# A Fourier-operator kernel: middle layers written out, the input loaded first and split on other engines, the first quad turned beside the lift

**Profile.** How to read it: one execution, slowest core, us unless ns; L and a number is a source line. 1 busy time by engine, 2 the same in 40 slices (tenths; PEclk the granted TensorE clock), 3 DMA queues, 4 the chain that set the end, 5 groups by cost and what they waited for, 6 DMA issues and landing times. The chain is left out here.

```text
span 3356.2 us, 99538 instructions
## 1 busy us (share of the span) xinstructions
PE 2496.2 (74%) x40740; PEld 1842.0 (55%) x40740; DVE 2054.3 (61%) x3430; ACT 1820.2 (54%) x2909; POOL 351.6 (10%) x318
## 2 busy tenths in 40 slices
PE   1887888788788868878887888888446656756665
PEld 0676775377676537667753766774234433443443
DVE  3665666756566676656667665666456566556655
ACT  2564656656565655556565655666224344434445
POOL 3000000200000020000002000000003223322324
PEclk9997988889898889989888998988658667767777
DMA  6455472326537242753623275452100000000000
GB/s 191 94 115 148 96 169 90 46 81 141 133 98 167 80 46 81 171 107 98 161 83 43 81 178 101 140 119 81 33 4 1 8 9 6 3 9 8 1 4 8
DMA packets 615062, 271.20 MB, mean 81 GB/s; under 512 B 441750, under 2 KB 608910, under 8 KB 609294
## 3 DMA queue, kind: packets, MB, share of 16 engines
q1 hardware_dynamic: 614606, 264.63, 33.2%
HBM read 170.78 MB, written 93.80 MB: 79 GB/s over the span
## 5 line engine op out<-in xcount | busy, mean ns | idle before, releaser
L731 PE MATMUL psum<-f_hl,pixT 128*128 128x40 f16 x8192 | 276.8, 187 | 153.5 <-DVE rows L622 72.8
L703 PE MATMUL psum<-act_hl,conv_hl 128*128 128x512 f16 x1536 | 379.6, 383 | 2.3 <-issue 2.3
L605 DVE TENSOR_TENSOR act_hl<-act,act_hl 128x1024 f16<-128x1024 f32 x256 | 313.7, 1225 | 77.0 <-ACT act L449 72.6
L731 PEld LDWEIGHTS psum<-f_hl,pixT 128*128 128x128 f16 x8192 | 253.1, 101 | 185.9 <-issue 90.4
L712 PE MATMUL psum<-ident,act_hl 128*128 128x128 f16 x4096 | 319.5, 232 | 20.1 <-DVE pixT L609 17.0
L622 DVE TENSOR_TENSOR rows<-psum,rows 128x320 f16<-128x320 f32 x512 | 231.0, 486 | 152.9 <-ACT rows L457 151.0
L457 ACT ACTIVATE rows<-psum 128x320 f16<-128x320 f32 x512 | 207.6, 449 | 204.3 <-PE psum L731 199.9
L1317 POOL TENSOR_TENSOR eg_hl<-eg,eg_hl 128x384 f16<-128x384 f32 x256 | 239.9, 938 | 657.7 <-ACT eg_hl L1357 655.5
L449 ACT ACTIVATE act<-psum,bias 128x1024 f32<-128x1024 f32 x256 | 274.4, 1111 | 60.2 <-PE psum L768 60.1
L655 DVE TENSOR_TENSOR v_out<-psum,v_out 128x512 f16<-128x512 f32 x320 | 206.2, 686 | 141.0 <-ACT v_out L497 140.9
L712 PEld LDWEIGHTS psum<-ident,act_hl 128*128 128x128 f16 x4096 | 261.9, 105 | 30.6 <-DVE pixT L609 23.2
(11 more groups left out here) (210 smaller groups left out, 4661.5 us busy)
## 6 DMA issues: line engine op xcount, KB each, us to landing
scratch_dram<-v_out SPq DMA_DIRECT2D x160, 512.0 KB, 4.1
v_rows<-scratch_dram SPq DMA_DIRECT2D x160, 512.0 KB
v_rows<-scratch_dram SPq DMA_DIRECT2D x160, 256.0 KB
mixw<-split_weights_dram SPq DMA_DIRECT2D x64, 240.0 KB, 5.9
mixw<-split_weights_dram SPq DMA_DIRECT2D x64, 160.0 KB, 5.1
act_hl<-in_sw_dram SPq DMA_DIRECT2D x4, 1600.0 KB, 9.0
v_rows<-in_x_dram SPq DMA_DIRECT2D x8, 768.0 KB, 13.1
split_weights_dram<-pixT SPq DMA_DIRECT2D x2, 1600.0 KB, 14.3
```

The lines of the kernel that those rows point to most:

```text
L605: nc.vector.tensor_tensor(act_chunk(1, at), act_whole(n), act_chunk(0, at), ALU.subtract).then_inc(act_low, 1)
L703: last = nc.tensor.matmul(out, weights[a], data[b], start=start and n == 0, stop=stop and n == 2)
L731: last = nc.tensor.matmul(rows_bank(t)[:, TJ * j:TJ * (j + 1)], whole, f1_hl[:, s, :], start=s == 0, stop=s == 1)
```

**Starting point.**

| what | value |
|---|---|
| time, median of 3 runs (lowest to highest) | 3350.79 us (3349.7 to 3356.55) |
| time of the profiled execution; its span | 3358.13 us; 3356.2 us |
| PE busy; mean granted clock | 2496.2 us (74%); 0.84 |
| DVE, ACT, POOL busy | 2054.3, 1820.2, 351.6 us |
| ACT, 128x1024 to float32 (L449), mean of one | 1111 ns |
| DVE subtract 128x1024 (L605), mean of one | 1225 ns |
| copy of a turned part, 128x512: ACT (L453), DVE (L609) | 587, 689 ns |
| store of two split layers (`split_weights`), issue to landing | 14.3 us |

**Task.**

```python
def spectral_conv(x, w):
    x_ft = rfft2(x, norm='ortho')
    out = einsum('bixy,ioxy->boxy', x_ft[:, :, :20, :20], w)
    return irfft2(zero_padded(out), s=(64, 64), norm='ortho')

x = coords @ fc0_w + fc0_b                       # the lift, 3 -> 32 channels
x = transpose(x, (0, 3, 1, 2))
for sw, cw, cb in four_layers:
    x1 = spectral_conv(x, sw)
    x2 = einsum('bchw,oc->bohw', x, cw) + cb
    x = gelu(x1 + x2)
x = transpose(x, (0, 2, 3, 1))
x = gelu(x @ fc1_w + fc1_b)                      # the head
h = (x @ fc2_w + fc2_b)[..., 0]
h = concatenate([h, txt], axis=1)
h = h + attention(layernorm(h))
h = h + experts(layernorm(h))                    # 8 experts, top 2
```

**Patch.** Layers 1 and 2 are written out in Python on every engine, so that PE and ACT read layer weights and bias at their fixed places and DVE's copies of them are gone. The last group is a second copy of the code outside the loop on ACT and DVE (SP had that already; PE keeps its loop of four). The first group's input is issued ahead of the first store. POOL splits only that first input, in four parts, before it waits for the constants, and makes the lift's weights once, in a place of their own. For later groups ACT makes the high quarter and DVE the low quarter of the input after steps 22, 24, 26 and 28 of the head. The turn of the first quad is spread over lift chunks 6 to 13 on PE, its copies behind chunks 7 to 14 on ACT and DVE.

```diff
-        lift_w = v_out[0:XK, 0, 0, :, :].rearrange("p y n -> p (y n)").rearrange("p (s q n) -> p s q n", s=2, q=GQ)
+        lift_w = sb("lift_w", [XK, 2, GQ, 128], F16)
...
+        X_PARTS = 4
+        TURN_AT = 6
+        X_STEPS = (22, 24, 26, 28)
...
# SP
+            load_x(0)
             store_split(0)
...
             for l in range(1, LAYERS):
                 store_split(l)
-                if l == 1:
-                    load_x(0)
...
-                src = split_weights[bass.ds(l, 1), :, :].rearrange("a p (k m o) -> (a p) k m o", k=KYS, o=C)
+                src = split_weights[l, :, :].rearrange("p (k m o) -> p k m o", k=KYS, o=C)
...
-                with sp.Fori(0, LAYERS) as l:
+                for l in range(LAYERS):
                     passes(g, l)
...
# POOL (split_x(g), called for every group, is gone)
+            pool.wait_ge(x_loaded, 48)
+            pool.sem_inc(pool_passed, 1)
+            for part in range(X_PARTS):
+                nc.gpsimd.tensor_copy(x_part(x_half, part), x_part(x_in, part)).then_inc(x_high, 1)
+            pool.wait_ge(x_high, X_PARTS)
+            for part in range(X_PARTS):
+                nc.gpsimd.tensor_tensor(x_part(x_half, part)[64:XK, :], x_part(x_in, part)[64:XK, :], x_part(x_half, part)[64:XK, :], ALU.subtract)\
+                    .then_inc(x_low, 1)
+            pool.wait_ge(x_low, X_PARTS)
+            pool.sem_inc(pool_passed, 1)
             pool.wait_ge(consts_ready, 1)
-            split_x(0)
+            for s in range(2):
+                for q in range(GQ):
+                    nc.gpsimd.tensor_tensor(lift_w[:, s, q, :].rearrange("p (n b) -> p n b", b=QB),
...
# ACT
-            def head(g, part):
+            def head(g, part, next_x):
...
+                    if next_x and n in X_STEPS:
+                        if n == X_STEPS[0]:
+                            act.wait_ge(x_loaded, g * 48 + 96)
+                        at = X_STEPS.index(n)
+                        nc.scalar.activation(x_part(x_half, at), x_part(x_in, at), ACT.Copy).then_inc(x_high, 1)
...
-            with act.Fori(0, GROUPS) as g:
+            def group(g, last=False):
                 act.wait_ge(head_stored, g * (2 * 16) + FIRST)
                 for n in range(CHUNKS):
...
-                act.wait_ge(w_stored[0], 16 * (LAYERS // 2))
-                act.wait_ge(w_stored[1], 16 * (LAYERS // 2))
-                for n in range(0, 8, 2):
-                    copy_turned(first_turn(g, 0, 0), n)
+                    m = n - TURN_AT - 1
+                    if m == 0:
+                        act.wait_ge(w_stored[0], 16 * (LAYERS // 2))
+                        act.wait_ge(w_stored[1], 16 * (LAYERS // 2))
+                    if 0 <= m < 8 and m % 2 == 0:
+                        copy_turned(first_turn(g, 0, 0), m)
                 one_pass(g, 0, 0, None)
                 one_pass(g, 0, 1, (0, 0))
-                with act.Fori(1, LAYERS - 1) as l:
+                for l in range(1, LAYERS - 1):
                     one_pass(g, l, 0, (l - 1, 1))
                     one_pass(g, l, 1, (l, 0))
...
+            with act.Fori(0, GROUPS - 1) as g:
+                group(g)
+            group(GROUPS - 1, last=True)
# DVE (its group() changes as ACT's does)
-            def layer_consts_of(l, half):
-
-                nc.vector.tensor_copy(conv_hl[:, half, :, :], conv_all[:, bass.ds(l, 1), :, :].rearrange("p a s n -> p (a s) n")).then_inc(layer_consts, 1)
-                nc.vector.tensor_copy(bias[:, half:half + 1], bias_all[:, bass.ds(l, 1)]).then_inc(layer_consts, 1)
-
...
+                    if next_x and n in X_STEPS:
+                        at = X_STEPS.index(n)
+                        dve.wait_ge(x_high, g * X_PARTS + X_PARTS + at + 1)
+                        nc.vector.tensor_tensor(x_part(x_half, at)[64:XK, :], x_part(x_in, at)[64:XK, :], x_part(x_half, at)[64:XK, :], ALU.subtract)\
+                            .then_inc(x_low, 1)
...
# PE
-                pe.wait_ge(layer_consts, p * 2 + 2)
...
-                        three(bank(banks + u), [conv_hl[:, half, s, :] for s in range(2)], [act_hl[:, q, at:at + 8, s, :] for s in range(2)], True, False)
+                        three(bank(banks + u), [conv_all[:, l, s, :] for s in range(2)], [act_hl[:, q, at:at + 8, s, :] for s in range(2)], True, False)
...
-                pe.wait_ge(head_copied, g * 2 + FIRST)
-                for n in range(8):
-                    turn_at(g, 0, 0, n)
+                    if n == TURN_AT:
+                        pe.wait_ge(head_copied, g * 2 + FIRST)
+                    if 0 <= n - TURN_AT < 8:
+                        turn_at(g, 0, 0, n - TURN_AT)
...
-                with pe.Fori(1, LAYERS - 1) as l:
+                for l in range(1, LAYERS - 1):
                     one_pass(g, l, 0, (l - 1, 1))
                     one_pass(g, l, 1, (l, 0))
```

More of the change, by code:

```diff
@@ L132, in build_operator @@
         conv_all = sb("conv_all", [128, LAYERS, 2, 128], F16)
-        conv_hl = sb("conv_hl", [128, 2, 2, 128], F16)
         bias_all = sb("bias_all", [128, LAYERS], F32)
@@ L137, in build_operator @@
         lift_hl = sb("lift_hl", [XK, 2, C], F16)
-        bias = sb("bias", [128, 2], F32)
         lift_b = sb("lift_b", [128, 1], F32)
@@ L174, in build_operator @@
         x_loaded = sem("x_loaded")
-        lift_step = sem("lift_step")
-        lift_ready = sem("lift_ready")
-        layer_consts = sem("layer_consts")
+        lift_set = sem("lift_set")
+        x_high = sem("x_high")
+        x_low = sem("x_low")
         pixels_turned = sem("pixels_turned")
@@ L226, in build_operator @@
         HCH = CHUNKS // 2
-        LIFT_STEPS = 2 * GQ + 1
+        X_PARTS = 4
+        TURN_AT = 6
+        X_STEPS = (22, 24, 26, 28)
         ALL_CH = CHUNKS + PASSES * HCH
@@ L276, in chunk_banks, with x_part @@
             return bank(2 + 2 * (n % 3), 2)
+        def x_part(t, part):
+            return t[:, PIX // X_PARTS * part:PIX // X_PARTS * (part + 1)]
         def turned_part(n):
@@ L407, in _ @@
                 pool.sem_inc(counted, FIRST)
[L409 to L426, removed]
@@ new lines, in _ @@
+            pool.wait_ge(x_low, X_PARTS)
+            pool.sem_inc(pool_passed, 1)
+            pool.wait_ge(consts_ready, 1)
+            for s in range(2):
+                for q in range(GQ):
+                    nc.gpsimd.tensor_tensor(lift_w[:, s, q, :].rearrange("p (n b) -> p n b", b=QB),
+                                            lift_hl[:, s, :].unsqueeze(2).to_broadcast([XK, C, QB]),
+                                            places[0:XK, QB + QB * q:QB + QB * (q + 1)].unsqueeze(1).to_broadcast([XK, C, QB]),
+                                            ALU.mult).then_inc(lift_set, 1)
@@ L430, in _ @@
+            pool.wait_ge(lift_set, 2 * GQ)
             pool.wait_ge(w_stored[1], 16 * (LAYERS // 2))
             nc.gpsimd.memset(mixw[:, 3:5, :, :, :].rearrange("p k s x n -> p (k s x n)").bitcast(F32), 0.0).then_inc(w_zeroed, 1)
-            with pool.Fori(1, GROUPS) as g:
-                split_x(g)
         @block.scalar
@@ L499, in inverse @@
             def inverse(g, l, half, between=None):
-                act.wait_ge(layer_consts, (g * PASSES + l * 2 + half) * 2 + 2)
                 for n in range(HCH):
@@ L506, in inverse @@
                         nc.scalar.activation(act_chunk(0, HCH * half + n), chunk_banks(n).rearrange("p (h w) -> p h w", w=S), ACT.Gelu,
-                                             bias=bias[:, half:half + 1]).then_inc(act_high_act, 1)
-                    activate(first_chunk(g, l, half), n, ACT.Gelu, bias[:, half:half + 1])
-            def head(g, part):
+                                             bias=bias_all[:, l:l + 1]).then_inc(act_high_act, 1)
+                    activate(first_chunk(g, l, half), n, ACT.Gelu, bias_all[:, l:l + 1])
+            def head(g, part, next_x):
                 first = g * STEPS_H
@@ L544, in _ @@
                 one_pass(g, LAYERS - 1, 1, (LAYERS - 1, 0), last=True)
-                head(g, 0)
+                head(g, 0, False)
                 act.wait_ge(hidden_low, g * STEPS_H + 16)
                 inverse(g, LAYERS - 1, 1, lambda: head_copy(g, 0))
-                head(g, 1)
+                head(g, 1, not last)
                 head_copy(g, 1)
+            with act.Fori(0, GROUPS - 1) as g:
+                group(g)
+            group(GROUPS - 1, last=True)
         @block.vector
@@ L637, in one_pass @@
                     inverse(g, *inverse_of)
-                layer_consts_of(l, half)
                 for step in range(KYS + 2):
@@ L674, in head, with group @@
                     nc.vector.tensor_reduce(head_sum[:, 128 * q:128 * (q + 1)].rearrange("p (m w) -> p m w", m=4), both, AX.X, ALU.add).then_inc(head_summed, 1)
-            with dve.Fori(0, GROUPS) as g:
+            def group(g, last=False):
                 for n in range(CHUNKS):
@@ L680, in _ @@
```

(18 more changed lines are left out.)

**Estimate beforehand.** At each of four places one wait was taken to set the end; gains of 18 + 18 + 15 + 13 = 64 us gave 3287 us, simpler waits perhaps a little more. Forecast 3285 us, range 3252 to 3312 us.

**After the run.** Run time went down by 2.4%.

The changed kernel takes 3274.0 us (median of 4 runs, 3266.45 to 3275.86) against 3353.67 us before on the same chip: a ratio of 0.9757, 95% interval 0.9735 to 0.9779. That is 80 us, or 2.4%, where 66 us were forecast, and inside the forecast range.

The account below looks back on a forecast made before the run.

Parts of the forecast that it names:

- The overlapped turn: Between lift and rows: of 7.6 us, 4.8 gained in three groups, about 1 in the first: 15 us.
- The start: First group's lift: follows DVE's last weight split at about 54 us, not 72.42 us: 18 us gained.
- The loop's jump: Between layers 1 and 2: one jump of 3.22 us of issue per group goes: 13 us gained.
- The head: At three group changes: PE's 10.7 us of waits for DVE go, quarters return 4.5: 6 us each, 18 us.
- The danger that the forecast named: Written-out code fetched too late: 2.5 us at each of 32 passes, 80 us back, 3367 us; chance of slower 0.04.

**Why the prediction was right in its sum and wrong in its terms.**

The main cause of the 80 us is three waits that ended: PE's stalls behind a loop's jump (about 35 us), VectorE's instructions held up by GpSimd in the head (32 us), and the first group's wait for its input (20 us, net of a slower lift). The overlapped turn took some 12 us of it back in the later groups. Putting back PE's loop and GpSimd's split, each alone, brought 26.5 us and 30.2 us of the first two back; the third is read from the traces, and no run put the late input back. The measured 3274.0 us lay inside the forecast range (3252 to 3312 us, 3285 us forecast) by luck: two terms were too small by 37 us together, and one, with the wrong sign, was off by 27 us the other way.

- **The start: right wait, and a sum right by luck, 19 us against 20.1 us.** The step said that the lift would follow VectorE's last split of spectral weights, and that group 1 would gain 18 us there and 1 us in its turn. The wait was the one named: VectorE's first lift chunk began at 51.18 us, where that split ended. But the lift came 24.3 us earlier, not 18, and lift and turn together became 4.2 us longer (53.15 against 48.98 us), not 1 us shorter. The step had set PE's first product before (72.42 us) against the end of VectorE's split (52 us, and 2 us more); what follows that split is VectorE's first chunk, and in the kernel before it stood at 75.48 us:

```profile
75.48 1.28 DVE L679 SCALAR_TENSOR_TENSOR act_hl<-psum,lift_b,act_hl 128x1024 f16<-128x1024 f32 x1 [23.50 <-ACT act_hl L532]
```

  The copies did not wait for the last weight store: GpSimd's memset, which waits for it, began at 56.56 us, 5.3 us after the store's issue and not the 14.3 us used. Those 14.3 us are the row of the stores from `pixT`; the last store goes from `mixw`, and that row has 9.6 us in the kernel before and 6.8 us after. What lengthened the lift is the ring described below: with the turn put back behind the lift the first mixing came at 95.45 us instead of 101.26 us.

- **The loop's jump: right mechanism, term mis-sized, 13 us against 35.5 us.** The step took the 3.2 us of idle time seen before a group's first lift product as the price of any jump, once in each of four groups. Behind the jump from layer 1 to layer 2 PE stood twice, 4.62 and 6.24 us in the first group and 44.2 us over the four, and this could be read in the trace before. With PE's loop alone put back the kernel took 3306.96 us instead of 3274.0 us; with the loops of ScalarE, VectorE and SyncE put back and PE's not, 3262.07 us, so it was PE's jump and no other engine's. With PE's loop alone back, 26.5 of the 35.5 us returned in these passes; the other 9.0 us stay open. Why it is dearer than 3.2 us: with PE's loop back the last group's two stalls were 4.18 and 4.32 us, and with few bytes moved in that group 3.15 and 2.84 us. So it is two stalls, each then about as dear as the one between groups (3.2 to 3.7 us in the kernel before), and made longer by data moves under way (DMA share 0.93 to 1.05 in the kernel before at these jumps), as far as one run of one group shows it.
  The Trainium skill, Runtime: NRT & Kernel Launch, section Instruction fetch mechanics, says that fetching ahead is sequential, and that a taken branch out of the fetched window waits for a DMA fetch of its target. The traces agree: 9.9 to 12.3 us of issue per jump in the kernel before, one 16 KB packet on the instruction queue in each stall, and no such stall there in the written-out one. Over the whole execution that queue moved 346 or 347 packets in the kernels with PE's loop and 336 in those without.

- **The head: right mechanism, term mis-sized, 18 us against 32 us.** The step counted two waits of PE as recovered (3.31 and 7.43 us, 10.7 us) and took 4.5 us off for the quarters that ScalarE and VectorE split instead, 6 us in each of three groups. Both halves were off. From the head's second part to its end a group took 46.0 to 47.4 us with GpSimd's split beside it and 33.2 us without any (the last group), so the split cost 13 to 14 us, not 10.7. What the two waits left out is, for the most part, the clock: after each, the next six products took 2.72 us instead of 1.46 us, at a granted clock of 0.50 (1.2 GHz) instead of 1.00, 2.5 us in all. Windows of the kernel before, at the six products after the second wait and at a later six:

```profile
635.85:638.50 2.65, 2.65 (x16) 1.00 (x13) 2.46 (x3) 0.65 (x1) 0.00 (x0) 0.50 0.03 6
638.81:640.20 1.39, 1.39 (x16) 0.68 (x14) 0.45 (x1) 0.91 (x1) 0.00 (x0) 1.00 0.00 0
```

  (the third figure from the right is the granted clock.) The quarters on ScalarE and VectorE cost 1.1 to 2.7 us (35.4 to 37.1 us with them, 34.3 us in the last group without), not 4.5 us: part of the added work must have fallen into gaps of these engines, which no run isolated. With GpSimd's split put back the kernel took 3303.38 us, and the three stretches from the head's second part to the next lift took 150.7 us instead of 120.5 us.
  The Trainium skill, SBUF — State Buffer, section Who interferes with whom, says that a VectorE cast in a 2-port mode and a GpSimd instruction exclude each other, and so do a VectorE instruction with two SBUF inputs and a GpSimd instruction that reads SBUF: the one that comes first holds the other off for a whole instruction. The traces agree: a cast of 0.69 us took 8.42 us beside GpSimd's subtract of 8.69 us.

- **The overlapped turn: wrong, a gain of 14 us forecast and a loss of 12.6 us measured in groups 2 to 4.** The turn transposes the first quad on PE, and the rows are the first products that use it. The step charged the overlap only with VectorE's four copies (4 x 0.69 us) and took all the rest of the 7.6 us from the first transposition to the rows as gain. Two things fail in it. First, the order: each copy stood behind a lift chunk on its engine, and PE, which works in order, held the next lift product behind the transposition that waited for this copy. Two chunks then took 4.6 us where they had taken 2.4 us in the plain lift (one chunk every 1.19 us). Moving the copies ahead of the chunk, with the same instructions, brought lift to first mixing from 210.9 us to 187.3 us over four groups; with the turn behind the lift it was 193.5 us. Second, the size: part of the 7.6 us was already hidden. The timeline of the kernel before, second group:

```profile
656.98 17.96 DVE L679 SCALAR_TENSOR_TENSOR act_hl<-psum,lift_b,act_hl 128x1024 f16<-128x1024 f32 x15 [0.31 <-ACT act_hl L532]
```

  VectorE's last lift chunk ended at 656.98 + 17.96 = 674.9 us, 2.6 us after the first transposition (672.30 us), and the rows, which began at 679.91 us, wait for that chunk as well. So no more than 679.91 - 674.94 = 5.0 us could go, before the copies are paid for. Even in the better order the group gained 1.5 us from lift to rows (26.1 against 27.6 us), not 4.8 us.

- **The other passes: 6 us that were not forecast.** They lie scattered over 1650 us with both signs, and no run isolated them. ScalarE's, VectorE's and SyncE's written-out code is not their cause as far as the runs tell: looping it again cost nothing that shows (3262.07 us). The danger that the forecast named, written-out code that is fetched too late at every pass (80 us), hardly came: apart from the waits before a lift, PE has five waits on issue of over 1.5 us in the groups (1.97 to 2.83 us), 11.9 us in all; the kernel before, without the eight stalls, has three (1.73 to 2.61 us), 6.3 us in all.

**What to carry to other kernels.**

Price a loop's jump at the jump itself: look for "issue" waits of PE behind it while the DMAs are full, and write out the loop of that engine alone, since the others' loops were free here (3262 us with them, 3274 us without). When work is moved beside a stage, follow every queue's order: one copy placed behind a chunk instead of ahead of it closed a ring through PE, ScalarE and VectorE and turned a gain into a loss. And count what can be gained from the last thing that the next stage waits for, not from where the moved work starts.

**What the runs showed of the hardware that was not expected.**

A jump in PE's code cost 2.8 to 3.8 us per stall with the DMAs half idle or quiet and 3.9 to 6.7 us with full ones, and this place had two stalls. Each stall had one packet of about 16 KB of instructions in it. After such a stall, as after a long wait in the head, PE ran at half its clock: at the four jumps of the kernel before the granted clock was 0.50, and 0.55 to 0.88 there in the changed kernel.

GpSimd was held up too, not only VectorE. The split of the first input, four equal subtracts in the kernel after:

```profile
L417 POOL TENSOR_TENSOR v_rows<-v_rows x4: 2122/2130/5381, 30.0 to 36.3; 48x1024 f16<-48x1024 f32 x4
```

The columns are shortest, median and longest in ns. The longest began at 36.3 us. VectorE's weight split, which has two SBUF inputs, began at 36.15 us and kept its usual 3.5 us: here VectorE came first, and GpSimd's subtract seems to have waited for it (5.38 against 2.13 us).
